# Delta stage: K's sums of squares in fp32r, from a high and a low part of the squares

### What does this kernel compute?

```python
def _l2norm(x):
    return x * jax.lax.rsqrt(jnp.sum(x * x, -1, keepdims=True) + 1e-06)
...
q = _short_conv(x @ Wq, conv_q)
k = _short_conv(x @ Wk, conv_k)
v = _short_conv(x @ Wv, conv_v)
q = _l2norm(q.reshape(B, T, H, Dk))
k = _l2norm(k.reshape(B, T, H, Dk))
...
def step(S, inp):
    q_t, k_t, v_t, ge_t, b_t = inp
    S = S * ge_t[..., None]
    kv = jnp.einsum('bhk,bhkv->bhv', k_t, S)
    upd = (v_t - kv) * b_t[..., None]
    S = S + jnp.einsum('bhk,bhv->bhkv', k_t, upd)
    o_t = jnp.einsum('bhk,bhkv->bhv', q_t, S) * scale
    return (S, o_t)
```

### What does the change do?

From the second pair on, K's sums are no longer one fp32 product of ones with the squares. ScalarE squares K once more, rounded to fp32r (the high part), VectorE subtracts that from GpSimd's fp32 square (the low part, fp32r), and TensorE multiplies both parts by a constant fp32r matrix of ones (K.spare, all 1.0) and adds them up in one bank. The second head's sum moves from (6, 0) to (6, 1), the first transpose of V from (6, 1) to (6, 2), and the taking of the second sum from (6, 1) to (6, 2). The first pair and Q are unchanged.

```diff
-    LIN = (... (5, 1), (6, 0), (6, 1), (7, 0), (7, 2), (8, 1))
+    LIN = (... (5, 1), (6, 1), (6, 2), (7, 0), (7, 2), (8, 1))
-    TAKE = (... (5, 0), (5, 1), (6, 1), (7, 0), (7, 1), (8, 1), (8, 2))
+    TAKE = (... (5, 0), (5, 1), (6, 2), (7, 0), (7, 1), (8, 1), (8, 2))
...
+    SQUARE_HIGH, SQUARE_LOW = ((4, 1), (5, 2)), ((4, 2), (6, 0))
...
+        square_parts = [ctx.enter_context(nc.sbuf_tensor(f"dl_square_part{n}", [P, T], F32R)) for n in range(2)]
...
@@ tensor, A
-                    pe.wait_ge(*a_sq.at(i, square_of(i, n)))
-                    mm = nc.tensor.matmul(out[:, 0:width], ones, norm[:, n, 0:width], start=True, stop=True)
+                    if i == 0 or e0 == QS0:
+                        pe.wait_ge(*a_sq.at(i, square_of(i, n)))
+                        mm = nc.tensor.matmul(out[:, 0:width], ones, norm[:, n, 0:width], start=True, stop=True)
+                    else:
+                        pe.wait_ge(*a_low.at(i - 1, b + 1))
+                        for x in range(2):
+                            mm = nc.tensor.matmul(out[:], K.spare[:, 0:P], square_parts[x][:], start=x == 0, stop=x == 1)
@@ scalar, A, ahead of the SOFT and DECAY pieces
+                if i and at in SQUARE_HIGH:
+                    b = SQUARE_HIGH.index(at)
+                    act.wait_ge(*a_silu.at(i, silu_of(i, K0 + b)))
+                    act.wait_ge(*a_lin.at(i, lin_of(i, KS0 + b - 1)) if b else a_lin.at(i - 1, lin_of(i - 1, KS0 + 1)))
+                    nc.scalar.activation(square_parts[0][:], yk[:, b, :], ACT.Square).then_inc(a_high.sem, 1)
@@ vector, A, ahead of the SUM pieces
+                if i and at in SQUARE_LOW:
+                    b = SQUARE_LOW.index(at)
+                    dve.wait_ge(*a_sq.at(i, square_of(i, PB + b)))
+                    dve.wait_ge(*a_high.at(i - 1, b + 1))
+                    nc.vector.tensor_tensor(square_parts[1][:], norm[:, PB + b, :], square_parts[0][:].bitcast(F32), ALU.subtract).then_inc(a_low.sem, 1)
```

More of the change, by code:

```diff
@@ L1246, in delta_stage @@
     (Q0, K0, V0, G0, QS0, KS0, VT0, GT0) = range(0, 16, 2)
-    LIN = ((0, 0), (0, 1), (0, 2), (1, 0), (1, 1), (2, 0), (2, 2), (3, 0), (4, 0), (4, 2), (5, 1), (6, 0), (6, 1), (7, 0), (7, 2), (8, 1))
-    TAKE = ((0, 0), (0, 1), (0, 2), (1, 0), (1, 2), (2, 1), (3, 0), (3, 1), (4, 2), (5, 0), (5, 1), (6, 1), (7, 0), (7, 1), (8, 1), (8, 2))
+    LIN = ((0, 0), (0, 1), (0, 2), (1, 0), (1, 1), (2, 0), (2, 2), (3, 0), (4, 0), (4, 2), (5, 1), (6, 1), (6, 2), (7, 0), (7, 2), (8, 1))
+    TAKE = ((0, 0), (0, 1), (0, 2), (1, 0), (1, 2), (2, 1), (3, 0), (3, 1), (4, 2), (5, 0), (5, 1), (6, 2), (7, 0), (7, 1), (8, 1), (8, 2))
     SILU = ((0, 2), (1, 1), (1, 2), (2, 0), (2, 2), (4, 0))
@@ L1370, in delta_stage @@
             c_sl=PB * (NC_ - 1), c_nl=PB, c_wl=KC)
-        (a_took, a_silu, a_rs, a_abs, a_soft, a_ln, a_nega, a_dec, b_ts, b_zed, c_tt, c_kst, c_gs, c_u, c_o, c_sq, c_log, c_rs) = tallies(
-            "act", a_took=16, a_silu=6, a_rs=4, a_abs=PB, a_soft=PB, a_ln=PB, a_nega=2, a_dec=PB, b_ts=2 * (LEVELS - 1), b_zed=4 * (LEVELS - 1), c_tt=PB,
+        (a_took, a_silu, a_rs, a_high, a_abs, a_soft, a_ln, a_nega, a_dec, b_ts, b_zed, c_tt, c_kst, c_gs, c_u, c_o, c_sq, c_log, c_rs) = tallies(
+            "act", a_took=16, a_silu=6, a_rs=4, a_high=PB, a_abs=PB, a_soft=PB, a_ln=PB, a_nega=2, a_dec=PB, b_ts=2 * (LEVELS - 1), b_zed=4 * (LEVELS - 1), c_tt=PB,
             c_kst=PB, c_gs=PB, c_u=PB * NC_, c_o=PB * OC, c_sq=PB, c_log=PB, c_rs=PB)
-        a_conv, a_less, a_sp, a_nrm, a_nrm_k, b_init, b_m, b_got, b_tm, b_t2, c_r, c_s, c_nrm, c_add = tallies(
+        a_conv, a_less, a_sp, a_nrm, a_nrm_k, b_init, b_m, b_got, b_tm, b_t2, c_r, c_s, c_nrm, c_add, a_low = tallies(
             "dve", a_conv=6 * TAPS, a_less=PB, a_sp=3 * PB, a_nrm=PB, a_nrm_k=PB, b_init=1, b_m=2 * LEVELS, b_got=2 * (LEVELS + 1), b_tm=2 * LEVELS, b_t2=2 * (LEVELS - 1), c_r=PB * (NC_ - 1),
-            c_s=PB * (NC_ - 1), c_nrm=PB, c_add=KC)
+            c_s=PB * (NC_ - 1), c_nrm=PB, c_add=KC, a_low=PB)
         a_sq, a_ks, b_kd, b_qd, b_dec, c_gate = tallies(
```

### What does the profiler show before the change?

One profiled execution on the slowest core, in us unless ns is written; L12 is line 12 of the kernel. 1 busy time (PEld: TensorE's weight loads), 2 busy tenths in 40 slices (PEclk: granted clock), 3 DMA queues, 4 the chain that ended last, 5 costly groups with the idle time before them and its releaser, 6 DMA issues. The chain is left out here.

```text
span 909.7 us, 15882 instructions; the slowest of 8 cores (903.2 to 909.7 us)
## 1 busy us (share of the span) xinstructions
PE 843.3 (93%) x4924; PEld 686.4 (75%) x4924; DVE 612.2 (67%) x1295; ACT 567.4 (62%) x1278; POOL 500.6 (55%) x642
## 2 busy tenths in 40 slices
PE   7978999999979999996899999999999999999997
PEld 4436777777657888755788888888888888888776
DVE  4544555555545988678788787888878879765431
ACT  3955555555436666584676867768677686873542
POOL 0113444555414865236678687787877778677300
PEclk9979999999999999996999999999999999999999
DMA  7010454111022222052101002010020201000000
GB/s 231 0 47 31 148 196 160 48 46 48 1 84 55 79 66 58 11 150 89 54 23 56 1 25 65 25 65 2 24 66 24 66 1 36 2 13 1 2 0 12
DMA packets 20417, 48.02 MB, mean 53 GB/s; under 512 B 4688, under 2 KB 8272, under 8 KB 19440
## 3 DMA queue, kind: packets, MB, share of 16 engines
q1 hardware_dynamic: 20336, 47.02, 16.5%
HBM read 46.68 MB, written 0.33 MB: 52 GB/s over the span
## 5 line engine op out<-in xcount | busy, mean ns | idle before, releaser
L2147 POOL TENSOR_TENSOR dl_sides<-dl_sides,dl_dec 128x512 f32<-128x512 f32 x112 | 140.3, 1253 | 75.9 <-PE dl_k L1570 75.9
L1570 PE MATMUL dl_k<-dl_sides 128*128 128x128 f32 (+1 forms) x896 | 112.1, 278 | 2.2 <-POOL dl_sides L2147 1.2
L1570 PEld LDWEIGHTS dl_k<-dl_sides 128*128 128x128 f32 x896 | 108.7, 195 | 4.4 <-POOL dl_sides L2147 1.4
L1534 PE MATMUL dl_a<-XN_part,dl_w_part 128*128 128x512 f32 (+2 forms) x360 | 80.7, 362 | 10.5 <-DVE dl_yq L1949 8.6
L763 POOL TENSOR_TENSOR att_prob<-att_prob,att_inv 128x128 f32<-128x128 f32 (+1 forms) x64 | 45.6, 719 | 69.2 <-DVE att_inv L794 69.2
L1842 ACT ACTIVATE dl_z<-dl_t 64x128 f32<-64x128 f32 x192 | 52.1, 271 | 34.3 <-PE dl_t L1596 30.6
L1534 PEld LDWEIGHTS dl_a<-XN_part,dl_w_part 128*128 128x128 f32 x360 | 56.7, 194 | 20.6 <-DVE dl_yq L1949 10.2
L2028 DVE TENSOR_TENSOR dl_tm<-dl_tm,dl_t 128x256 f32<-128x256 f32 x112 | 46.6, 416 | 36.0 <-PE dl_t L1605 34.9
L1122 POOL TENSOR_TENSOR moe_up_part<-moe_up,moe_up_part 128x512 fp32r<-128x512 f32 x25 | 35.9, 1439 | 52.8 <-ACT moe_up_part L1063 52.8
L1596 PEld LDWEIGHTS dl_t<-dl_tm,dl_mt 128*128 128x128 f32 x384 | 48.0, 191 | 15.0 <-issue 11.3
L788 DVE CUSTOM_DVE_ANT_0 att_s<-att_s,causal 128x128 f32<-128x128 f32 (+1 forms) x64 | 31.9, 498 | 38.3 <-PE att_s L569 37.1
(11 more groups left out here) (348 smaller groups left out, 2272.9 us busy)
## 6 DMA issues: line engine op xcount, KB each, us to landing
dw_proj<-in_delta_w SPq DMA_DIRECT2D x8, 1152.0 KB, 5.5
att_w<-in_attn_w SPq DMA_DIRECT2D x16, 512.0 KB, 4.7
moe_up<-in_ff_up SPq DMA_DIRECT2D x5, 1024.0 KB, 7.8
dl_beta<-beta_rows SPq DMA_DIRECT2D x16, 256.0 KB, 3.4
moe_down<-in_ff_down SPq DMA_DIRECT2D x5, 512.0 KB, 8.6
dw_out<-in_delta_w SPq DMA_DIRECT2D x8, 256.0 KB, 5.4
moe_share<-route_rows SPq DMA_DIRECT2D x8, 256.0 KB, 3.4
moe_up<-in_ff_up SPq DMA_DIRECT2D x1, 1280.0 KB, 9.5
```

Of the source, the lines that this page charges most:

```text
L1534: mm = nc.tensor.matmul(out[:, 0:width], w_parts[w][:, b, (KC * m + c) * P:(KC * m + c + 1) * P], rhs(x, c), start=n == 0, stop=n == len(p ...
L1570: mm = nc.tensor.matmul(bank_k[b][:, c * CH:c * CH + reads * HALF], ks[p][:, at], second, start=True, stop=True)
L2147: nc.gpsimd.tensor_tensor(both, both, bcast(d.rearrange("p n two -> p two n"), 3, half), ALU.mult).then_inc(b_kd.sem, 1)
```

### How fast was the old version?

| | |
|---|---|
| time, median of 3 | 910.65 us (908.71 to 910.92) |
| profiled execution, its own time | 911.87 us |
| its span, slowest core | 909.7 us (cores 903.2 to 909.7) |
| TensorE matmul busy | 843.3 us, 93% |
| TensorE weight load busy | 686.4 us, 75% |
| VectorE busy | 612.2 us, 67% |
| ScalarE busy | 567.4 us, 62% |
| GpSimd busy | 500.6 us, 55% |
| window 540 to 580 us: PE, DVE, ACT, POOL | 38.5, 33.0, 30.0, 30.0 us of 40; granted clock 1.00 |

### Faster or slower?

New time over old: 1.0124, so slower.

The kernel got slower: 920.72 us (median of 5) against 909.32 us (median of 5), ratio 1.0124 with a 95% interval of 1.0110 to 1.0137. Medians here are over all executions, ratios and intervals over those alone in which no half of the chip showed a lower granted clock, so a ratio can differ a little from the quotient of the two medians.

A forecast was written before the change was run, and what follows sets the result against it. TensorE was taken as nearly always busy mid-stage, except waits for ScalarE or VectorE. Its saving less the other engines' delays left a net 0.8 us loss in six pairs: 910.65 + 5 = 915.6, expected 915.5 us, range 906 to 921.

The forecast's parts named there:

- TensorE saves 0.4 us per head: K's sums on TensorE: 0.86 us in fp32 against 0.47 us for two fp32r products; 5.5 us over 14 heads.
- The first head's 0.4 us come back as time: Step 5: the first head's cheaper sum gives back 0.4 us of the about 0.6 us by which both engines deliver later.
- ScalarE's square delays the copy by some 0.6 us, and TensorE's wait grows: Steps 5 and 6: an added 0.6 to 0.7 us square brings ScalarE's copy for the inversion's matmuls some 0.6 us later.
- VectorE, with its subtraction, delivers about 0.6 us later in step 5 too: Ahead of step 5: the first head's added subtraction, 0.69 us on VectorE, makes it deliver about 0.6 us later.
- The moved sum leaves a hole and lands on a busy TensorE: Step 6: the old sum's place, 573.56 to 574.58, is empty; sum and a transpose move behind the copy onto saturated TensorE.
- Six pairs lose 0.8 us each, and the pair without a recurrence beside it gives nothing or a little back: Whole delta stage: likeliest net loss 0.8 us per pair, about +5 us over six pairs; the remaining pair costs nothing.

### Why the direction was right and the size too small

The main cause is ScalarE's additional square of K, 0.61 us twice a pair. It stands in ScalarE's almost unbroken chain ahead of a copy for which TensorE already waited (0.43 us in step 5 before, 0.76 us there and 0.95 us in step 6 after). With the square alone taken out of the changed kernel the loss fell from 1.24% to 0.23%, that is from about 11.3 to 2.1 us. In the traces that is 0.71 us of the 1.58 us that a pair had lost, at the two products of the inversion, and another 0.45 us at a later place that the late square brings about together with the subtraction. The square is not the only cost: put alone into the kernel before it cost 5.4 us, and the moved sum alone 5.9 us.

- **TensorE saves 0.4 us per head.** Right as a duration: with only the fp32r sum put in, the stretch with the first head's sum fell from 3.15 to 2.75 us. The Trainium skill, page "FP8 and Floating Point Precision", section "TensorE Precision Notes", counts four passes for a true fp32 product; the trace agrees roughly, with 0.86 us for the fp32 sum and 0.24 us for an fp32r product of the same width.
- **The first head's 0.4 us come back as time.** Wrong. With only the fp32r sum put in the kernel took 0.9998 of the time before (0.9984 to 1.0011). What TensorE won in step 5 it spent waiting in step 6, where a transpose waited 0.62 instead of 0.28 us: ScalarE's output norm of another pair, and VectorE behind it, were no earlier. The prediction had booked this saving against the loss, and that made its sum too small.
- **ScalarE's square delays the copy by some 0.6 us, and TensorE's wait grows.** The path is right, the size too large. The square alone in the kernel before cost 0.59%, about 5.4 us. Its record lasts 0.61 us, but the next activation already starts 0.52 us after it (560.29 against 559.77), and short pauses of ScalarE close up behind it: counted from a step's first product with the keys, the copy came 0.34 us later in step 5 and 0.37 us in step 6, and TensorE lost 0.34 and 0.33 us.
- **VectorE, with its subtraction, delivers about 0.6 us later in step 5 too.** Nothing of this reached TensorE there: with the subtraction alone put in, steps 5 and 6 did not change by more than 0.01 us. It cost 3.2 us at a place that the prediction did not look at, the beginning of step 7. It pushes a 128x256 copy of VectorE from just ahead of a GpSimd product to just behind it, and the copy then takes 0.82 to 1.13 us instead of 0.29, with a TensorE transpose waiting for it: 0.45 us a pair. The Trainium skill, page "SBUF — State Buffer", section "Who interferes with whom", says that VectorE copies can hold a port pair that they share with GpSimd, and that whichever of the two starts second is blocked until the other has finished. The trace agrees: a copy that starts 0.06 us behind the 1.05 us product takes 1.13 us, and one that starts 0.38 us behind it takes 0.82 us; they end 0.14 and 0.15 us after it.
- **The moved sum leaves a hole and lands on a busy TensorE.** Right, and not given its own price. Moving the places alone cost 0.65%, 5.9 us, with the old fp32 sum. With the cheap sum the move takes 0.54 us a pair behind the product of step 6, which is more than the cheap sum gives: sum, move and subtraction without the square still lose 0.42 us a pair.
- **Six pairs lose 0.8 us each, and the pair without a recurrence beside it gives nothing or a little back.** Both terms were too small. In the pair without a recurrence beside it, TensorE's waits for ScalarE's copy in steps 5 and 6 grew from 0.36 and 0.28 us to 0.87 and 1.63 us, and the stretch from ScalarE's decay ahead of these steps (416.49 us before, 415.21 us after) to TensorE's first product of the next pair's turn (474.66 and 475.09 us) became 1.71 us longer. From the first product with the keys of step 5 to that of step 7 it was 1.20 us, from there to the next pair's turn 0.69 us, where a copy of VectorE takes 1.05 us behind a GpSimd product; the part ahead of step 5 was 0.18 us shorter. Seven pairs at 1.58 us are 11.1 us, where six at 0.8 had been taken. These waits before:

```profile
456.02 1.13 PE L1596 MATMUL dl_t<-dl_tm,dl_mt 128*128 128x128 f32 x8 [0.36 <-ACT dl_ts L1829]
...
462.26 1.13 PE L1596 MATMUL dl_t<-dl_tm,dl_mt 128*128 128x128 f32 x8 [0.28 <-ACT dl_ts L1829]
```

And after:

```profile
455.07 1.13 PE L1603 MATMUL dl_t<-dl_tm,dl_mt 128*128 128x128 f32 x8 [0.87 <-ACT dl_ts L1842]
...
461.57 1.13 PE L1603 MATMUL dl_t<-dl_tm,dl_mt 128*128 128x128 f32 x8 [1.63 <-ACT dl_ts L1842]
```

Put together for one pair: square 0.71, copy behind GpSimd 0.45, moved sum less its saving 0.42, in all 1.58 us. The loss was 11.4 us where about 5 had been forecast, 920.7 us instead of 915.5, at the upper edge of the range of 906 to 921. A pair's 1.58 us still lies within the 0.6 to 1.6 us that had been stated for it, but 0.45 us of it come from a place that the prediction did not have, so that the range held is in part luck.

Open: that VectorE's copy is held up by GpSimd was seen in start times and durations of several kernels, but no run took the GpSimd product away. The moved places and the cheap sum were run together only with the subtraction beside them, and no run put the sum of the changed kernel back to its old place. So the three terms of the pair hold for the order in which the parts were taken out, the square first, and in another order they can come out otherwise: put alone into the kernel before, the four parts add up to 1.94 us a pair and not to 1.58.

### What carries over to other kernels?

A cheaper instruction on the busiest engine saves time only where no other engine's chain ends a little later: follow the next wait behind it before booking the gain, even when the engine is 96% busy, as TensorE was here. Look at what feeds the waits that exist already, since additional work in an in-order chain ahead of such a wait is paid for beyond the pauses of the chain (here 0.34 of 0.61 us). And work that fills a wait is nearly free where it is and is paid for when it is moved behind the wait: taking the 0.86 us sum out of its place brought the next product only 0.12 us forward, and behind it cost 0.94 us.

### What did the hardware show that was not expected?

- A delay of VectorE of some 0.3 us turned a 0.29 us copy into one of 1.13 us, as it then started behind a GpSimd product (574.33 against 574.27) instead of ahead of it. In these runs the price of lateness was a step, not a slope. With the subtraction alone the copy was 0.33 us later than before and in the changed kernel 0.65 us later, counted from the first product with the keys of step 7, and a pair lost 0.45 us both times. With the subtraction in place and the square left out the copy stayed 0.35 us ahead of GpSimd, and nothing was lost there.
- The subtraction itself, with two inputs in SBUF, took 0.68 us when it ran with no GpSimd work beside it (at 565.73 us, GpSimd idle from 564.72 to 567.26), and 1.02 us at 576.20, where a GpSimd product ran from 575.63 to 576.68.
